# Local-attention stacks: probability sums from a column of ones in the values, masks written by ScalarE, VectorE instructions over two banks, and other orders of work

### Which function is being tuned?

```python
def attn_layer(x, Wqkv, qs, ksc, Wo):
    q, k, v = heads(x @ Wqkv)
    q, k = rotary(l2norm(q) * qs), rotary(l2norm(k) * ksc)
    sim = einsum('bhwie,bhwje->bhwij', windows(q), look_back(k)) * 8.0
    attn = softmax(where(mask, -max, sim), -1)
    return einsum('bhwij,bhwje->bhwie', attn, look_back(v)) @ Wo

def ffn_layer(x, g, bln, W1, b1, W2, b2):
    a, gate = split((layernorm(x) * g + bln) @ W1 + b1, 2)
    return a * gelu(gate) @ W2 + b2

def stack(x):
    for i in range(6):
        x = attn_layer(shift_tokens(x), ...) + x
        x = ffn_layer(shift_tokens(x), ...) + x
    return x

x = x + 0.5 * stack(layernorm(x))
x = x + memory_layer(layernorm(x))     # the part in the middle
x = x + 0.5 * stack(layernorm(x))
```

### What does the change do?

The values get a 65th column of ones for each head, so the product with the unnormalized probabilities also gives their sums; the separate sums over the probabilities go, and the reciprocal reads the product's bank. ScalarE copies the masks for both groups of the next stream into the score banks, in place of PE's mask products (the first stream of a stack keeps them); the second group gets columns of its own. Both score banks, and both product banks, become one tensor, so maxima, subtraction and scaling are one VectorE instruction for both. The clamp takes its factor from a second tensor instead of a constant. The orders on PE, ScalarE and VectorE change as shown. What is left out below renumbers semaphores, writes the two constant rows at the start, and puts a scratch buffer of the memory layer into the memory of v.

```diff
+VALUES = HEAD_DIM + 1
...
-        v = sb("v", [128, 2, WINDOWS, PAIRS * HEAD_DIM])
+        v = sb("v", [128, 2, WINDOWS, PAIRS * VALUES])
+        v_rows = sb("v_rows", [128, 2, PAIRS * VALUES])
+        shift_row = sb("shift_row", [128, 2 * GROUP_HEADS])
...
-        bank_s = [ps("bank_s0", 512), ps("bank_s1", 512)]
-        bank_o = [ps("bank_o0", 512), ps("bank_o1", 512)]
+        score_banks, out_banks = ps("bank_s", 1024), ps("bank_o", 1024)
+        bank_s = [score_banks[:, 0:512], score_banks[:, 512:1024]]
+        bank_o = [out_banks[:, 0:512], out_banks[:, 512:1024]]
...
             def scores(s, u):
-                wait(pe, diff_done, count(2, s, u - 1))
-                for e in range(2):
-                    pe.matmul(bank_s[e][:, 0:256], identb[:, :], mask[:, j, :], start=True, stop=False, skip_group_check=True)
+                if u:
+                    pe.wait_ge(diff_done, count(2, s, 0))
+                elif s % STREAMS == 0:
+                    wait(pe, diff_done, count(2, s - 1, 1))
+                    for e in range(2):
+                        pe.matmul(bank_s[e][:, 0:512].rearrange("p (u n) -> p u n", u=2), identb[:, :],
+                                  mask[:, j, :].unsqueeze(1).to_broadcast([128, 2, 256]), start=True, stop=False, skip_group_check=True)
+                else:
+                    pe.wait_ge(masks_done, s - s // STREAMS)
...
             def attend(s, u):
-                            d0 = HEAD_DIM * (GROUP_PAIRS * u + c)
-                            last = pe.matmul(bank_o[e][32 * g:32 * g + 32, 64 * c:64 * c + HEAD_DIM],
+                            d0 = VALUES * (GROUP_PAIRS * u + c)
+                            last = pe.matmul(bank_o[e][32 * g:32 * g + 32, VALUES * c:VALUES * (c + 1)],
                                              probT[rows, u, 128 * c + 32 * g:128 * c + 32 * g + 32],
-                                             v[rows, p, HALF_WINDOWS * j + g, d0:d0 + HEAD_DIM], start=True, stop=True)
+                                             v[rows, p, HALF_WINDOWS * j + g, d0:d0 + VALUES], start=True, stop=True)
...
                     if a is not None:
-                        probs_T(a, 1)
                         attend(a, 0)
                         keep_clock(pe, 6 * alone, SPARE_STACK)
+                        probs_T(a, 1)
...
                         transpose_qk(p, 1)
+                        transpose_qk(p, 2)
                     if a is not None:
                         keep_clock(pe, 7 * alone, SPARE_STACK)
                         means(a, 0)
                         keep_clock(pe, 5 * alone, SPARE_STACK)
-                    if p is not None:
-                        transpose_qk(p, 2)
-                    if a is not None:
                         means(a, 1)
...
             def fill(s, i):
-                    act.activation(v_rows[:, u, :], bank_p[i % 2][:, :], ACT.Copy).then_inc(v_done, 1)
+                    act.activation(v_rows[:, u, :].rearrange("p (c d) -> p c d", c=PAIRS)[:, :, 0:HEAD_DIM],
+                                   bank_p[i % 2][:, :].rearrange("p (c d) -> p c d", c=PAIRS), ACT.Copy).then_inc(v_done, 1)
...
+            def fill_masks(s):
+
+                act.wait_ge(diff_done, count(2, s, 1))
+                act.activation(score_banks[:, :].rearrange("p (b n) -> p b n", b=4), mask[:, (s + 1) % HALVES, :].unsqueeze(1).to_broadcast([128, 4, 256]),
+                               ACT.Copy).then_inc(masks_done, 1)
...
                     if a is not None:
                         exps(a, 0)
                         probs_out(a, 0)
+                    if p is not None:
+                        fill(p, 0)
+                    if a is not None:
                         exps(a, 1)
                     if p is not None:
-                        fill(p, 0)
                         fill(p, 1)
                     if a is not None:
                         probs_out(a, 1)
                     if p is not None:
                         fill(p, 2)
                         fill(p, 3)
+                    if a is not None and (a + 1) % STREAMS:
+                        fill_masks(a)
+                    if p is not None:
                         fill(p, 4)
+                    if a is not None:
+                        out_out(a, 0)
+                    if p is not None:
                         norms(p, 0)
-                    if a is not None:
-                        out_out(a, 0)
+                        fill(p, 5)
+                    if a is not None:
                         out_out(a, 1)
                     if p is not None:
                         qk_out(p, 0)
-                        fill(p, 5)
                         norms(p, 1)
                         qk_out(p, 1)
...
-                dve.tensor_scalar(ssq[:, u, :, :], ssq[:, u, :, :], NORM_FLOOR, LN_SHIFT, ALU.max, ALU.mult).then_inc(clamp_done, 1)
+                sums = ssq[:, u, :, :].rearrange("p k h -> p (k h)")
+                dve.scalar_tensor_tensor(out=sums, in0=sums, scalar=NORM_FLOOR, in1=shift_row[:, :], op0=ALU.max, op1=ALU.mult).then_inc(clamp_done, 1)
+
+            def group_of(banks, u, width):
+
+                return banks[:, :].rearrange("p (e n) -> p e n", e=2)[:, :, width * u:width * u + 256].rearrange("p e (c k) -> p e c k", c=GROUP_PAIRS)
 
             def score_maxima(s, u):
 
                 dve.wait_ge(s_full, count(2, s, u))
-                for e in range(2):
-                    s3 = bank_s[e][:, 0:256].rearrange("p (c k) -> p c k", c=GROUP_PAIRS)
-                    dve.tensor_reduce(smax[:, u, e, :], s3, AX.X, ALU.max).then_inc(max_done, 1)
+                dve.tensor_reduce(smax[:, u, :, :], group_of(score_banks, u, 256), AX.X, ALU.max).then_inc(max_done, 1)
 
             def shift_scores(s, u):
 
                 wait(dve, prob_done, count(2, s - 1, u))
-                d = diff[:, u, :].rearrange("p (c e k) -> p c e k", c=GROUP_PAIRS, e=2)
-                for e in range(2):
-                    dve.wait_ge(max_done, count(4, s, 2 * u + e))
-                    s3 = bank_s[e][:, 0:256].rearrange("p (c k) -> p c k", c=GROUP_PAIRS)
-                    last = dve.tensor_tensor(d[:, :, e, :], s3, smax[:, u, e, :].unsqueeze(2).to_broadcast([128, GROUP_PAIRS, 64]), ALU.subtract)
-                last.then_inc(diff_done, 1)
-
-            def prob_sums(s, u):
-                dve.wait_ge(prob_done, count(2, s, u))
-                dve.tensor_reduce(psum[:, u, :], prob[:, u, :].rearrange("p (h k) -> p h k", k=64), AX.X, ALU.add).then_inc(sum_done, 1)
-                dve.wait_ge(sum_done, count(2, s, u))
-                dve.reciprocal(rsum[:, u, :], psum[:, u, :]).then_inc(rsum_done, 1)
+                dve.wait_ge(max_done, count(2, s, u))
+                dve.tensor_tensor(diff[:, u, :].rearrange("p (c e k) -> p e c k", c=GROUP_PAIRS, e=2), group_of(score_banks, u, 256),
+                                  smax[:, u, :, :].unsqueeze(3).to_broadcast([128, 2, GROUP_PAIRS, 64]), ALU.subtract).then_inc(diff_done, 1)
+
+            def out_group():
+
+                return out_banks[:, :].rearrange("p (e n) -> p e n", e=2)[:, :, 0:GROUP_PAIRS * VALUES].rearrange("p e (c d) -> p e c d", c=GROUP_PAIRS)
+
+            def out_sums(s, u):
+                dve.wait_ge(o_full, count(2, s, u))
+                dve.reciprocal(rsum[:, u, :].rearrange("p (e c) -> p e c", e=2), out_group()[:, :, :, HEAD_DIM]).then_inc(rsum_done, 1)
 
             def out_norm(s, u):
-                dve.wait_ge(o_full, count(2, s, u))
                 dve.wait_ge(rsum_done, count(2, s, u))
                 wait(dve, ot_full, count(2, s - 1, u))
-                for e in range(2):
-                    o3 = bank_o[e][:, 0:256].rearrange("p (c d) -> p c d", c=GROUP_PAIRS)
-                    r = rsum[:, u, :].rearrange("p (c e) -> p c e", e=2)[:, :, e]
-                    last = dve.tensor_tensor(o[:, u, :].rearrange("p (c e d) -> p c e d", c=GROUP_PAIRS, e=2)[:, :, e, :], o3,
-                                             r.unsqueeze(2).to_broadcast([128, GROUP_PAIRS, HEAD_DIM]), ALU.mult)
-                last.then_inc(o_done, 1)
+                dve.tensor_tensor(o[:, u, :].rearrange("p (c e d) -> p e c d", c=GROUP_PAIRS, e=2), out_group()[:, :, :, 0:HEAD_DIM],
+                                  rsum[:, u, :].rearrange("p (e c) -> p e c", e=2).unsqueeze(3).to_broadcast([128, 2, GROUP_PAIRS, HEAD_DIM]), ALU.mult)\
+                    .then_inc(o_done, 1)
...
                         score_maxima(a, 1)
-                        shift_scores(a, 1)
                     if f is not None:
                         ffn_out(f)
                     if a is not None:
-                        prob_sums(a, 0)
-                        prob_sums(a, 1)
+                        shift_scores(a, 1)
                     if p is not None:
                         rotate(p, 0)
                         rotate(p, 1)
+                    if a is not None:
```

(73 more changed lines are left out.)

### What did one profiled run look like?

The page is one execution under the profiler, slowest core; times in us unless marked ns, Lnnn a source line. Parts: engine busy times, 40 slices in busy tenths (PEclk is TensorE's granted clock), DMA queues, the critical chain, the costliest instruction groups (busy, mean ns, idle before and its releaser), DMA issues.

```text
span 863.6 us, 24703 instructions; the slowest of 8 cores (855.6 to 863.6 us)
## 1 busy us (share of the span) xinstructions
PE 747.1 (87%) x9221; PEld 524.8 (61%) x9221; DVE 664.9 (77%) x2330; ACT 498.7 (58%) x1222; POOL 341.2 (40%) x613
## 2 busy tenths in 40 slices
PE   4799999799999778888888888877899999998997
PEld 1466666566667456666666666653466666666666
DVE  3688888778874678888888888884688888788884
ACT  2476767567775644444444444443466767776774
POOL 1454545344445633233233222221454545444440
PEclk9799999999999955555555555556799999999999
DMA  8414262616262000000000000000426252625230
GB/s 261 109 48 134 54 175 53 171 46 178 52 180 66 1 0 2 0 1 0 2 1 0 1 0 2 1 1 9 129 52 180 51 178 51 182 54 178 52 97 8
DMA packets 41856, 59.60 MB, mean 69 GB/s; under 512 B 8588, under 2 KB 27016, under 8 KB 40200
## 3 DMA queue, kind: packets, MB, share of 16 engines
q1 hardware_dynamic: 41736, 58.01, 23.6%
HBM read 34.26 MB, written 0.13 MB: 40 GB/s over the span
## 4 chain that ended last, share of the span: by engine, by line
DVE 34%; issue 29%; POOL 17%; PE 12%; ACT 7%; DMA 1%; POOLq 0%; DVEq 0%; SPq 0%
POOL turned L1421 6%; POOL diff L1415 6%; DVE poly L525 6%; PE bank_o L641 4%; DVE res L557 4%; DVE cap L529 4%; DVE prod L1256 3%; DVE ssq L1268 3%; DVE prod L1260 3%; ACT root L662 3%; DVE bank_o L518 2%; POOL turned L1427 2%; DVE o L1304 2%; DVE ssq L1272 2%; DVE fac L529 2%
## 5 line engine op out<-in xcount | busy, mean ns | idle before, releaser
L641 PE MATMUL bank_o<-terms,ones 128*128 128x40 f32 x512 | 165.4, 425 | 38.2 <-POOL terms L754 30.2
L641 PEld LDWEIGHTS bank_o<-terms,ones 128*128 128x128 f32 x512 | 128.1, 311 | 89.8 <-POOL terms L754 68.1
L906 PE MATMUL bank_p<-wqkv,xs 128*128 128x512 f32 x288 | 152.4, 641 | 16.6 <-DVE prod L1260 8.3
L1421 POOL TENSOR_TENSOR turned<-prod 128x512 f32<-128x512 f32 x96 | 120.1, 1272 | 92.4 <-DVE prod L1260 92.4
L754 POOL TENSOR_TENSOR terms<-fac 128x20 f32<-128x20 f32 x254 | 55.7, 219 | 182.3 <-DVE fac L529 181.1
L669 ACT ACTIVATE w_rows<-cap,res 128x20 f32<-128x20 f32 x256 | 80.0, 312 | 76.4 <-DVE cap L529 75.1
L662 ACT ACTIVATE root<-res 128x1 f32<-128x1 f32 x256 | 51.9, 203 | 76.5 <-DVE res L557 76.5
L1415 POOL TENSOR_TENSOR diff<-diff,rnorm 128x512 f32<-128x512 f32 x48 | 50.0, 1043 | 114.6 <-DVE diff L1288 114.6
L906 PEld LDWEIGHTS bank_p<-wqkv,xs 128*128 128x128 f32 x288 | 48.3, 194 | 73.8 <-DVE prod L1260 36.0
L1427 POOL TENSOR_TENSOR turned<-turned,rnorm 128x512 f32<-128x512 f32 x48 | 50.0, 1042 | 77.9 <-ACT rnorm L1117 77.6
L1109 ACT ACTIVATE sq<-bank_p 128x512 f32<-128x512 f32 x96 | 57.4, 597 | 36.0 <-PE bank_p L906 20.7
(11 more groups left out here) (223 smaller groups left out, 1432.2 us busy)
## 6 DMA issues: line engine op xcount, KB each, us to landing
v<-v_rows SPq DMA_DIRECT2D x360, 64.0 KB, 2.0
wqkv<-in_w_qkv SPq DMA_DIRECT2D x12, 1536.0 KB, 10.4
wo<-in_w_o SPq DMA_DIRECT2D x12, 512.0 KB, 5.8
w<-in_w SPq DMA_DIRECT2D x12, 341.0 KB
scale_in<-in_scales SPq DMA_DIRECT2D x12, 128.0 KB, 5.2
w<-in_w SPq DMA_DIRECT2D x12, 128.0 KB
const<-in_consts SPq DMA_DIRECT2D x1, 706.0 KB, 5.6
w<-in_w SPq DMA_DIRECT2D x12, 42.5 KB
```

Source lines behind the costliest of these rows:

```text
L641: pe.matmul(bank_o[t % 2][:, 0:ROW], g.ones[:, :], g.terms[:, t, :], start=True, stop=True).then_inc(coef_full, 1)
L906: pe.matmul(bank_p[i % 2][:, :], xs[:, HALF * j:HALF * j + HALF], wqkv[:, p, at:at + GROUP], start=True, stop=True).then_inc(proj_full, 1)
L1421: pool.tensor_tensor(turned[:, n, :], prod[:, n % 2, 0, :], prod[:, n % 2, 1, :], ALU.add).then_inc(turned_done, 1)
```

### How long did it take before?

| what | us |
| --- | --- |
| median of 3 runs | 867.43 (866.83 to 868.06) |
| the profiled execution's own time | 865.41 |
| its span on the slowest core (core 3) | 863.6 |
| PE matmul busy | 747.1 (87%) |
| PE weight load busy | 524.8 (61%) |
| VectorE busy | 664.9 (77%) |
| ScalarE busy | 498.7 (58%) |
| GpSimd busy | 341.2 (40%) |
| spans of the eight cores | 855.6 to 863.6 |
| granted TensorE clock of the cores, share of full speed | 0.814 to 0.822 |

### What was expected?

Bound: each slot's loop from FFN's end through VectorE's rotations to the output product, plus a weight-load wait every second slot. 22 x 0.5 = 11 us plus 2 us from load waits, 867.4 - 13 = 854 us, range 841 to 866.

### Did it help?

Faster: a run takes 1.5% less time than it did.

The changed kernel takes 854.40 us (median of four runs, 852.13 to 855.70) against 867.74 us of the kernel before in the same rounds (866.83 to 868.69): a ratio of 0.9847, with a 95% interval of 0.9823 to 0.9871. That is 13.3 us less. Three medians further down (861.45, 867.92 and 859.50 us) count runs in which one die had a lower granted clock; without these runs they are 860.79, 867.70 and 859.36 us, and the ratios leave them out.

A forecast was written before the change was run, and what follows sets the result against it.

The forecast's parts named there:

- only the sums ahead of the first rotation count, and the net is 0.5 us a slot: VectorE, per slot: of two removed 0.69 us sums only the part before the first rotation counts; net 0.5 of 2.2 us.
- the FFN's end frees 0.3 us: VectorE, per slot: the 0.74 us score subtraction leaves the way of the FFN's end, freeing perhaps 0.3 us.
- the late reciprocals cost: VectorE, between rotations: two reciprocals (0.20 us) now sit there and count against the gain.
- a wait for a weight load bounds every second slot: PE, second attention product: every second slot it stands until a weight load issued about 10.6 us before is in, hiding VectorE gains.
- the 2 us that earlier loads were to bring: SP: second values copy moves ahead, loads start earlier, about 0.6 us; eleven load waits add 2 us in all.
- 22 slots of 0.5 us and 2 us more: Whole kernel: some 22 full slots at 0.5 us give 11 us, load waits 2 us; 867.4 - 13 = 854 us.
- the clamps save about 0.8 us a slot: VectorE: two clamps averaging 0.59 us save about 0.8 us if the other form takes a reciprocal's 0.20 us.
- The other side: ScalarE's mask copy (at most 1.2 us) and late reciprocals delay the second output copy 0.3 us a slot: 874 us; slower 0.13.

### Why was the prediction right in time, and where it was wrong?

**The main cause.** The gain comes from when the first rotation of a slot can start, and from how little of that is lost behind it, not from how much VectorE has to do. The probability sums stood ahead of the rotations and tied them to the last exponential. Once the attention product delivers the sums, the FFN's end can pass the score subtraction, ScalarE's first square can pass the second exponential, and the first rotation starts 0.63 us earlier in a slot (7.72 against 8.35 us). Slots fall from 20.55 to 19.95 us, and 20 full slots make 12 of the 13.3 us. With all orders put back and the rest of the change kept, the kernel took 867.92 us, as before, though VectorE was busy for 46 us less: the first rotation still started 0.37 us earlier, but 0.28 us were lost again between the rotations, where the two reciprocals now stand, each right ahead of its scaling, and a slot took 20.45 us. With the FFN's end put first in the kernel before, where the sums still stand ahead of the rotations, it took 887.23 us. So the column of ones makes the orders possible, and the orders make 0.5 of the 0.6 us a slot. The other orders were not put into the kernel before.

**That only the sums ahead of the first rotation count, and the net is 0.5 us a slot: right.** The prediction allowed 0.5 us of 2.2 us of VectorE time per slot. The trace shows 0.6. The rest turned into waits: VectorE waited 6.7 us in all for the square before and 40.3 us after.

**That the FFN's end frees 0.3 us: right.** The columns are written 0.36 us earlier. With this order alone undone they come 0.28 us later, and the kernel took 861.45 us, about 7 us more, with slots of 20.2 us. The prediction gave this 0.3 of its 0.5 us; it is about half of the gain.

**That the late reciprocals cost: right, but small.** From the first to the last rotation a slot now takes 6.38 us against 6.27, although two reciprocals of 0.20 us are in it, since merged instructions save a little and the reciprocals are spread among other work. With each scaling right behind its own reciprocal the kernel took 859.50 us, 5 us more. The prediction counted only the reciprocals themselves; how they are spread decides what they cost.

**That a wait for a weight load bounds every second slot: wrong.** This step took one slot of the trace for the rule. That slot took 25.3 us; the next longest of the 20 full slots of the same core took 21.05, and nearly all were 20.5 to 20.6, whether a load fell in them or not. The product that stood still has no wait for weights in it either; what it most likely waited for, its own instructions, stands at the end. So VectorE's gain was not lost in every second slot, and the 2 us that earlier loads were to bring have nothing to rest on. That the total came out at 854 us is in part luck, as two terms were off against each other: 22 slots of 0.5 us and 2 us more were put down, where 20 of 0.6 us and about 1 us from other parts were there. That last 1 us was not traced.

**That the clamps save about 0.8 us a slot: mis-sized, and not by their form.** The prediction took a clamp of the other form to last as long as a reciprocal, 0.20 us; on average it fell from 0.59 to 0.31 us, so two save 0.56. But with the old form put back in the changed kernel it took 0.12 and 0.49 us, as the new form does, and the new form with all orders put back took 0.16 and 0.95 us. Its length is the work of the neighbour: it runs until an add of GpSimd ends, and that add now ends at another moment. The time stayed at 853.99 us with the old clamps and masks, so the two together brought no gain that shows.

**The other side, that ScalarE's mask copy would push the output copy back: it did not happen.** The copy takes 1.02 us of ScalarE, but with PE's mask products back the slots took 20.0 us against 19.95.

**How far the parts add up.** Undoing the FFN's end order adds 0.25 us a slot and undoing the spread of the reciprocals 0.15 to 0.2; undoing all orders adds 0.5. But the order on ScalarE can't be read alone: with the exponential ahead of the square, and all else as changed, the slot grew by 1.15 us (874.78 us), more than with all orders undone, as the exponential is late only when the subtraction is. The worth of the remaining orders on PE and ScalarE was not measured.

### What carries over to other kernels?

An engine with a fixed order pays for an instruction by what stands behind it: ask which instruction waits for something late and what is queued behind it, before counting busy time. Here work that was moved out of an engine was worth little until the orders that it forced were changed too, and an order that helped in one arrangement cost time in the other, so test them together. Before a wait in one slot goes into a sum, count in how many slots of the trace it is there.

### What did the runs show of the hardware?

A clamp of 16 columns on VectorE, from SBUF to SBUF, ends with the GpSimd instruction that runs when it starts: in the kernel before and in the changed one, each of the 192 second clamps of a slot on the eight cores ended 0.03 to 0.05 us behind it. With the constant form before, the second clamp of a slot started at 194.42 and took 1.14 us, to 195.56; GpSimd's two adds ran from 193.02 to 195.53. In the changed kernel the two-tensor form started at 205.57 and ended at 206.06, and the first of two adds that began at 204.76 ended, with 1.27 us each, at 206.03. Alone the clamp takes 0.12 to 0.17 us in either form. The Trainium skill, "SBUF — State Buffer", section "Summary: rules for kernel authors", says that a VectorE instruction in a 2-port mode, or with two SBUF inputs while GpSimd reads SBUF, blocks against a GpSimd instruction until the first of the two has finished; the rows agree for the two-tensor form. The form with a constant waits just the same, which agrees if it runs in a 2-port mode; no row shows the mode.

VectorE does not pass an instruction that waits: with the FFN's end first in the kernel before, the sum waited 0.99 us for the exponential and the rotation behind it stood too. The Trainium skill, "PSUM — Partial Sum Buffer", section "Engine vs sequencer instructions", calls the queue of VectorE strictly first in, first out, and this trace agrees.

PE stops in single slots in the middle of a product or of its transposes, and no engine releases it. The places are those of the program: in the kernel before, six of the eight cores stopped ahead of the same matmul, for 1.2 to 3.4 us, and with the FFN's end put first in that kernel all eight did, for 1.0 to 2.7 us. In the traces of the eight kernels on eight cores each PE stopped 62 times for more than 1.2 us without a releaser. Each of the 62 stops ended 2.2 to 3.1 us after a packet of 16 KB had started on the DMA queue that the page names "q8 instruction"; a random moment in the stacks has such a start at that distance in 12% of cases. So PE most likely waited for its own instructions; no run changed when they are loaded, so this is not shown.
